# Moving TensorE's idle products between stages of a gated-attention and expert kernel, and spreading one pair of scatters

## The edit

In the first stage the idle products go: 6 behind each of two groups of statistics, and 5 + 3 before the transposes of each of four pairs of groups, 44 in all, with their waits. In the gates' chain 4 come in behind the scaled logits and 3 behind the decay sums. Behind the schedule 14 become 5. The second chunk of the step of chunks 10 and 11 is scattered one round later, behind the last h2, as the second chunks of the earlier steps already were.

```diff
                 for c in range(NCH):
                     s = STEP_OF[c]
-                    if n == ROW_AT[s] + (c > STEPS[s][0] and c < 10):
+                    if n == ROW_AT[s] + (c > STEPS[s][0]):
                         scatter(c)
...
-            pe.wait_ge(s_const, N_CONST)
-            for i in range(2):
-                pe.wait_ge(s_var1, i + 1)
-                idle_products(6, 2)
             for g in range(0, NG, 2):
-                pe.wait_ge(s_h, g + 1)
-                idle_products(5, IDLE_FRONT)
-                pe.wait_ge(s_h, g + 2)
-                idle_products(3, IDLE_FRONT)
                 rk_transposes(g)
                 rk_transposes(g + 1)
...
+            pe.wait_ge(s_gz, 1)
+            idle_products(4, 5)
             pe.wait_ge(s_decay, 1)
             pe.matmul(bank[3][:, 0:NT], triu[:], decay, start=True, stop=True)
             pe.matmul(bank[3][:, NT:2 * NT], ones[:], decay, start=True, stop=True).then_inc(s_decp, 1)
+            idle_products(3, 5)
             pe.wait_ge(s_dec3, 1)
...
             pe.wait_ge(s_rows, 1)
             idle_products(4, IDLE_TAIL)
             pe.wait_ge(s_sched, 1)
-            idle_products(14, IDLE_TAIL)
+            idle_products(5, IDLE_TAIL)
```

## The computation

```python
h = layernorm(x) * (1 + ca) + sa
rk = h / norm(h);  gate, beta = sigmoid(h @ Wg.T), sigmoid(h @ Wb.T)
decay = -exp(A_log) * softplus(h @ Wa.T + dt_bias)
dec = cumsum(decay, within a chunk)
x = x + ga * (h + (scan_over_chunks(rk, v, beta, dec) * gate) @ W_out.T)
h2 = layernorm(x) * (1 + cb) + sb
e = argmax(h2 @ centroids.T);  alpha = sigmoid(max affinity)
z = layernorm(h2) * ln_g[e] + ln_b[e]
y = h2 + relu(z @ w1[e].T + b1[e]) @ w2[e].T + b2[e]
out = x + gb * (alpha * y + (1 - alpha) * h2)
```

## Where the time went without the edit

| | |
|---|---|
| time, median of 3 runs | 324.1 us (322.9 to 327.76) |
| the profiled execution | 324.93 us, its span 323.0 us |
| mean granted TensorE clock | 0.894 |
| PE, busy | 252.0 us (78%) |
| DVE, busy | 239.6 us (74%) |
| ACT, busy | 211.8 us (66%) |
| POOL, busy | 162.0 us (50%) |
| idle products (L1401), 81 of them | 25.9 us busy, 471 ns each, 4.3% of the chain that ended last |

### Its profile

How to read it: one execution, slowest core, us unless ns; L and a number is a source line. 1 busy time by engine, 2 the same in 40 slices (tenths; PEclk the granted TensorE clock), 3 DMA queues, 4 the chain that set the end, 5 groups by cost and what they waited for, 6 DMA issues and landing times.

```text
span 323.0 us, 8054 instructions
## 1 busy us (share of the span) xinstructions
PE 252.0 (78%) x2155; PEld 215.1 (67%) x2156; DVE 239.6 (74%) x973; ACT 211.8 (66%) x737; POOL 162.0 (50%) x236
## 2 busy tenths in 40 slices
PE   0929596798665777999999988435899999999960
PEld 0407464675554466899989887321499999989950
DVE  3799934478999944479999999966078787777860
ACT  2169973498899831468888687462477777677720
POOL 6018894788484100123576776786034444444450
PEclk9995768599999967999999999855999999999995
DMA  7720000000000430000111822232414333333200
GB/s 199 200 80 1 0 3 0 0 4 0 0 0 4 170 94 0 2 0 3 36 48 58 294 65 70 72 122 105 116 30 111 84 96 90 100 86 91 82 31 0
DMA packets 20212, 20.57 MB, mean 64 GB/s; under 512 B 7616, under 2 KB 18116, under 8 KB 19920
## 3 DMA queue, kind: packets, MB, share of 16 engines
q1 hardware_dynamic: 17392, 13.78, 15.3%
q0 software_dynamic: 2784, 6.37, 5.6%
HBM read 12.56 MB, written 8.01 MB: 64 GB/s over the span
## 4 chain that ended last, share of the span: by engine, by line
PE 49%; ACT 20%; DVE 18%; issue 6%; DMA 2%; POOL 2%; SPq 1%; ACTq 0%; DVEq 0%; POOLq 0%
PE bank L1684 11%; PE bank L1694 11%; PE bank L1401 4%; PE bank L1465 2%; PE bank L1423 2%; ACT kd_all L737 2%; ACT wkbe_all L735 2%; ACT vb_all L744 2%; DMA x_all<-x 2%; PE bank L1561 2%; PE bank L1568 2%; ACT rk_all L676 2%; ACT rk_all L662 1%; DVE ring L1121 1%; PE bank L1551 1%
## 5 line engine op out<-in xcount | busy, mean ns | idle before, releaser
L622 POOL DMA_INDIRECT out<-h_all,vb_all x39 | 38.1, 977 | 52.4 <-DVE h_all L1340 50.9
L1684 PE MATMUL bank<-vb_all,rk_all 128*128 128x128 f32 x312 | 43.7, 283 | 1.4 <-ACT vb_all L857 1.4
L1694 PE MATMUL bank<-m_all,h_all 128*128 x312 | 42.1, 278 | 2.1 <-issue 1.0
L1319 DVE TENSOR_SCALAR h_all<-bank,b_sb 128x128 f32<-128x128 f32 x78 | 23.8, 347 | 24.2 <-PE bank L1684 19.2
L1694 PEld LDWEIGHTS bank<-m_all,h_all 128*128 128x128 f32 x312 | 37.9, 192 | 4.0 <-issue 3.9
L1684 PEld LDWEIGHTS bank<-vb_all,rk_all 128*128 128x128 f32 x312 | 37.8, 191 | 2.1 <-ACT vb_all L857 2.0
L605 POOL DMA_INDIRECT bucket<-work,slot_i x32 | 32.0, 999 | 8.0 <-issue 7.7
L596 POOL TENSOR_TENSOR ring<-ring,mods 128x256 f32<-128x256 f32 x16 | 11.6, 725 | 44.6 <-DVE ring L1121 44.6
L857 ACT ACTIVATE vb_all<-bank,ln_b_sb,ln_g_sb 128x128 f32<-128x128 f32 x39 | 17.9, 459 | 21.0 <-PE bank L1676 19.7
L1401 PE MATMUL bank<-ones_bf,ident_bf 128*128 128x512 bf16 x81 | 25.9, 471 | 4.1 <-DVE sched_i L1300 2.8
L853 ACT ACTIVATE rk_all<-rkT_all 128x512 f32 x39 | 24.5, 633 | 6.5 <-issue 6.1
(11 more groups left out here) (259 smaller groups left out, 816.8 us busy)
## 6 DMA issues: line engine op xcount, KB each, us to landing
vb_all<-bucket SPq DMA_DIRECT2D x39, 130.0 KB, 2.1
x_all<-x SPq DMA_DIRECT2D x8, 256.0 KB, 5.3
rkT_all<-w_t SPq DMA_DIRECT2D x1, 2048.0 KB, 7.6
m_all<-w_t SPq DMA_DIRECT2D x1, 2048.0 KB, 8.7
bucket<-blank SPq DMA_DIRECT2D x1, 1040.0 KB, 5.1
out<-h_all,vb_all POOLq DMA_INDIRECT x39, 2.2
bucket<-work,slot_i POOLq DMA_INDIRECT x32, 2.6
h_all<-b SPq DMA_DIRECT2D x1, 512.0 KB, 4.5
```

What stands on the lines that cost most here:

```text
L622: pool.indirect_dma_start(out=out_rows, out_offset=bass.IndirectOffsetOnAxis(ap=tile_rows[u][:, COL_ID:COL_ID + 1].bitcast(U32), axis=0), ...
L1319: ins = dve.tensor_scalar(hidT[u % 2][:, c * P:(c + 1) * P], bank[2 + u % 2][:, c * P:(c + 1) * P], b1_sb[:, c:][:, bass.ds(e // P, 1)], 0 ...
L1684: ins = pe.matmul(bank[2 + 2 * half + u % 2][:, at * P:(at + 1) * P], w1_tile[:, u % 4, c * P:(c + 1) * P], zT[u % 2], start=True, stop=True)
L1694: ins = pe.matmul(bank[6 + u % 2][:, 0:D], hidT[u % 2][:, c * P:(c + 1) * P], w2_rows[:, c * D:][:, bass.ds(e, D)], start=(c == 0), stop=( ...
```

## Expected

It took TensorE's idle products to lie on the first stage's path and GpSimd's last scatter to set the expert loop's start. Terms -1.7 - 0.8 + 0.5 + 1.2 = -0.8 us took 324.1 to 323.3 us, range 318.5 to 326.5.

## On the chip

Slower: a run takes 0.74% more time than it did.

| | before | after |
|---|---|---|
| time, median of 20 runs each | 325.49 us (322.9 to 328.4) | 328.1 us (324.88 to 331.41) |
| ratio | | 1.0074, 95% interval 1.0045 to 1.0102 |
| profiled execution, its span | 324.93 us, 323.0 us | 327.92 us, 326.0 us |
| mean granted TensorE clock | 0.894 | 0.856 |

The change made the kernel slower by 0.74%, some 2.4 us; by the medians of all runs it is 0.80%, 2.6 us. Ratios here leave out the slow runs, those over 1.5% above a kernel's fastest (6 of 20 after the change, 6 of 12 in experiment 1, 7 of 12 in experiment 6), so the medians of all runs stand beside them.

What follows compares the result with a forecast made beforehand.

Steps and rivals of the forecast that it cites:

- The expert loop's start: Start of the expert loop: TensorE idle some 4 us before it, first tiles perhaps at half the clock, +1.2 us.
- The first stage: First stage: idle products of 3.43 and 1.75 us leave the chain, only a part comes back, -1.7 us.
- the case in which nothing comes back: First stage: no gain if TensorE's clock stays low to the stage's end.
- The gates' chain: Gates and decay stage: seven added products fit TensorE's waits and bring the clock's rise forward, -0.8 us.
- The scatters: Kernel's end: schedule 2 us earlier, but GpSimd's last scatter keeps the loop from starting earlier; short stall, +0.5 us.
- strongest case for the other side: Half clock through the whole first stage and the expert loop's first 8 us, 4 us lost there, about 328 us.

Runs made afterwards that it cites:

- experiment 1: The changed kernel with 14 instead of 5 idle products behind the schedule; ratio to the kernel before 0.9963, median 326.02 us.
- experiment 6: The changed kernel with 13 instead of 4 idle products ahead of the wait for the first rows; ratio 1.0059, median 329.85 us.

## Review

### Why the prediction was wrong

The main cause of the measured outcome (ratio 1.0074, some 2.4 us slower) is the cut from 14 to 5 idle products behind the schedule. They had filled TensorE's wait for the first expert tile. With them back in the changed kernel the first five tiles took 10.01 us instead of 13.55 us and the ratio was 0.9963; by the medians of all runs it was 1.0022 instead of 1.0080, which is 1.9 of the 2.6 us. The cut alone, in the kernel before, gave 1.0035 and 12.64 us. With the nine products put ahead of the wait for the schedule's first rows instead, TensorE still waited idle for the tile and the loss stayed: 13.06 us, and 1.0059 (1.017 by medians). What brings the rest is not settled: without the first stage's idle products alone the kernel gave 1.0031, and a stage ahead of the scan (the joins) took longer, but with them back in the changed kernel it was no faster.

**The expert loop's start: the failing step.** The prediction saw the mechanism: the first load is set by the last scatter, so TensorE would sit idle ahead of the loop, and the first tiles might run at half the clock. It priced that at +1.2 us, by likeness to the decay stage, which had started with 4 us at half the clock. That term was mis-sized. Measured in the trace: an idle wait of 2.97 us, the granted clock at 0.50 from 230 to past 238 us, and +3.53 us. At the low clock each of the first three tiles took 3.0 to 3.6 us instead of 2.0 to 2.1 us. The Trainium skill, "TensorE: Matmul & The Clock Gate", section "HAM oscillation — how this bites in real kernels", describes a loop in which a wait for a DMA lets the clock drop, so that the next products start at the lower level. This trace agrees: the wait was for the tile's load, and the products behind it took 2.08 us for eight instead of 1.16 us.

**The first stage: the other failing step.** The prediction took 1.7 us off, for 3.43 and 1.75 us of idle products that left the chain, and named the case in which nothing comes back: the clock at half to the stage's end. That case came. The granted clock is 0.50 from 17 us to 56 us, where it was 0.70 before, and the logits are read at 53.38 us instead of 53.62 us, 0.24 us sooner. That is within the spread between traces: 52.75 to 53.96 us in five traces without these idle products, 52.05 to 53.62 us in three with them. Real products at half the clock took the place of fillers: the last 16 logits started 1.86 us sooner and took 3.59 us instead of 1.96 us. With the first stage's idle products taken out and nothing else changed the kernel was slower, 1.0031 (1.0001 to 1.0062).

**The gates' chain.** Predicted -0.8 us, in this trace -1.50 us: the decay stage starts at a granted 1.00 where it had 0.54. It is not to be relied on: of five traces with the seven products only two show it, and four of these kernels issue the same instructions up to that stage. The Trainium skill, same page, section "What you observe" of Part 1, says that the moment of the clock's rise differs from run to run; these traces agree: the stretch takes 25.18 us in two, where the granted clock is 1.00 from 60 to 64 us, and 26.62 to 26.76 us in three, where it is 0.53 to 0.73.

**The scatters.** Right: the schedule came sooner, and the expert loop did not follow it. From the scan's last step to the first rows of the schedule it is 23.13 us instead of 23.97 us, to the first expert tile 30.47 us instead of 30.39 us. The predicted +0.5 us of a stall was +0.08 us at the tile. But the fillers behind the schedule now end earlier against the tile, and the wait behind them is longer: 1.58 us with the cut alone, 2.54 us with the spread scatters and the gates' products as well.

**What it didn't see.** The joins ahead of the scan took 1.19 us longer. In all five traces without the first stage's fillers this stretch took 24.68 to 26.18 us, in the three with them 23.40 to 23.49 us. The clock goes with it: from 107 to 135 us the granted clock is 0.82 in those three and 0.70 to 0.76 in the five. How fillers fifty microseconds earlier decide that was not settled. It isn't the main cause: with the nine products of the tail back, most of the loss went although the stretch took 26.18 us; and with the first stage's fillers back in the changed kernel the stretch was 23.49 us and the ratio 1.0110 (1.0067 to 1.0152, six runs), no better.

The forecast sum was -0.8 us, 323.3 us with 326.5 us as the upper end; 328.1 us was measured. Of the 4.8 us between, 1.4 us are not the change's: the forecast started from 324.1 us, the median of 3 runs, and 20 runs of the same kernel gave 325.49 us. The prediction's own strongest case for the other side, half the clock through the whole first stage and the first 8 us of the loop, is what happened in these two places. That it also named about 328 us is in part luck: it rests on the lower start, and it has neither the gates' gain of 1.50 us nor the joins' loss of 1.19 us.

### What to carry to other kernels

Filler products earned their place here by what stood right behind them: in a wait ahead of a stage that keeps TensorE busy, they had to reach to that wait's end. Such a wait can depend on another engine (here GpSimd's last scatter and the load behind it). Bringing forward what starts the fillers, without bringing forward what ends the wait, then widens the gap (here from 1.58 to 2.54 us in two traces); count the fillers anew. Count them for either clock: 18 of them took 5.87 us before the change, and 6.76 us in the kernel without the first stage's fillers, where they held the first tile back. When fillers are taken off the chain, price the real work behind them at half the clock, and take the case that the clock is lost at full price, not at its likelihood.

### What the runs showed of the hardware

With the 14 products cut to 5 and nothing else changed, a wait of 1.58 us ahead of the loop was followed by a clock of 0.60 and 0.50 in the first tiles, right behind a stretch at 0.88 (226 to 230 us). In the changed kernel TensorE worked from 230 us on, and the clock was back at 1.00 only behind 238 us. Yet between 230 and 234 us of the kernel before, TensorE was busy for 1.27 and 1.49 us of each 2 us and the clock stayed at 1.00.

The times of one kernel spread widely: 322.9 to 328.4 us before, 324.88 to 331.41 us after, 321.16 to 328.77 us with the tail's fillers back in the changed kernel. One trace of such a kernel shows one draw of where the clock rises; a gain of 1.5 us in one stage of one trace was absent in three of five.
